# Five convolutions and a position bias: units 4 to 7 of x rounded in pairs, some of their passes on GpSimd, first tasks ordered by band

**Trace summary.** One profiled execution on the slowest core, in us unless ns is written; L12 is line 12 of the kernel. 1 busy time (PEld: TensorE's weight loads), 2 busy tenths in 40 slices (PEclk: granted clock), 3 DMA queues, 4 the chain that ended last, 5 costly groups with the idle time before them and its releaser, 6 DMA issues.

```text
span 445.2 us, 17332 instructions; the slowest of 8 cores (442.4 to 445.2 us)
## 1 busy us (share of the span) xinstructions
PE 419.1 (94%) x7816; PEld 169.7 (38%) x7816; DVE 287.1 (64%) x503; ACT 312.0 (70%) x501; POOL 125.1 (28%) x192
## 2 busy tenths in 40 slices
PE   0588999999999999999999999999999999999996
PEld 0233353343434344443443333443433333453452
DVE  5998899788667766676767766656764415141515
ACT  6988968899948769695878769695867244252830
POOL 0001250213504073242604163222805042142210
PEclk9989999999999999999999999999999999999999
DMA  8833311007060422406060422403020201101105
GB/s 192 263 102 90 105 50 49 3 4 191 4 189 5 92 102 56 138 3 190 4 192 3 112 84 52 141 4 119 3 96 3 97 2 48 51 33 68 63 36 190
DMA packets 14906, 35.94 MB, mean 81 GB/s; under 512 B 1648, under 2 KB 2416, under 8 KB 14832
## 3 DMA queue, kind: packets, MB, share of 16 engines
q1 hardware_dynamic: 14832, 34.83, 26.3%
HBM read 18.05 MB, written 16.78 MB: 78 GB/s over the span
## 4 chain that ended last, share of the span: by engine, by line
PE 91%; DVE 3%; DMA 2%; issue 1%; POOL 1%; ACT 1%; SPq 0%; DVEq 0%; POOLq 0%
PE psum L387 53%; PE psum L428 33%; PE psum L487 2%; PE psum L353 2%; DMA x_in<-in_x 2%; PE psum L330 1%; POOL t L1036 1%; DVE mag L792 1%; ACT t L610 0%; DVE mag L800 0%; DVE q L817 0%; PE psum L401 0%; POOL t L1045 0%; DVE t L851 0%; ACT dist L576 0%
## 5 line engine op out<-in xcount | busy, mean ns | idle before, releaser
L387 PE MATMUL psum<-t,w 64*64 64x512 f32 (+2 forms) x2112 | 230.3, 581 | 0.0
L428 PE MATMUL psum<-t,w 32*32 32x512 f32 (+3 forms) x4224 | 149.3, 580 | 2.3 <-ACT t L594 1.4
L387 PEld LDWEIGHTS psum<-t,w 64*64 64x64 f32 x2112 | 77.3, 132 | 144.2 <-issue 141.8
L1036 POOL TENSOR_SCALAR t<-t,cst 128x16 f32<-128x16 f32 (+3 forms) x96 | 49.2, 536 | 272.8 <-ACT t L610 202.4
L610 ACT ACTIVATE t<-psum,cst 128x1024 f32<-128x1024 f32 (+33 forms) x48 | 51.5, 1103 | 90.4 <-PE psum L387 49.4
L428 PEld LDWEIGHTS psum<-t,w 32*32 32x32 f32 x4224 | 70.7, 103 | 69.0 <-issue 50.1
L644 ACT ACTIVATE hid<-logs,cst,gain 128x64 f32<-128x64 f32 (+31 forms) x256 | 89.6, 451 | 1.7 <-PE psum L387 1.7
L890 DVE SCALAR_TENSOR_TENSOR o<-psum,b_out,t 128x256 f32<-128x256 f32 (+31 forms) x126 | 51.5, 480 | 48.0 <-issue 35.9
L867 DVE SCALAR_TENSOR_TENSOR t<-psum,cst,t 128x512 f32<-128x512 f32 x64 | 43.6, 744 | 32.3 <-PE psum L428 19.7
L851 DVE TENSOR_SCALAR t<-psum,cst 128x1024 f32<-128x1024 f32 (+16 forms) x25 | 23.1, 946 | 59.0 <-PE psum L387 33.6
L1067 POOL TENSOR_TENSOR t<-t,early 128x224 f32<-128x224 f32 (+23 forms) x48 | 35.0, 760 | 13.5 <-ACT early L624 13.4
(11 more groups left out here) (53 smaller groups left out, 207.0 us busy)
## 6 DMA issues: line engine op xcount, KB each, us to landing
out<-o SPq DMA_DIRECT2D x64, 256.0 KB, 3.9
x_in<-in_x SPq DMA_DIRECT2D x31, 516.0 KB, 6.9
w<-in_w SPq DMA_DIRECT2D x4, 192.0 KB, 7.1
x_in<-in_x SPq DMA_DIRECT2D x2, 258.0 KB, 3.9
raw<-in_w SPq DMA_DIRECT2D x1, 192.0 KB, 2.6
cst<-in_const SPq DMA_DIRECT2D x1, 152.5 KB, 10.7
```

The source lines that it names most:

```text
L387: mm = pe.matmul(put[HALF * z:HALF * (z + 1), 2 * band + p, lo:lo + n], big_w[lanes, band, dx], cols(src, lanes, 2 * band + z), start=begi ...
L428: mm = pe.matmul(put[at:at + QUAD, 2 * band + p, lo:lo + n], small_w[lanes, band, dx], cols(src, lanes, 2 * band + z), start=begin and dx ...
L1036: a = pool.tensor_scalar(edge, edge, cst[:, keep:keep + 1], None, ALU.mult)
```

**Starting point.**

| | before |
|---|---|
| time, median of 3 runs (lowest to highest) | 447.14 us (446.43 to 447.99) |
| the profiled execution's own time, span of its slowest core | 447.05 us, 445.2 us |
| spans of the 8 cores | 442.4 to 445.2 us |
| busy in the span: TensorE, VectorE, ScalarE, GpSimd | 94%, 64%, 70%, 28% |
| TensorE busy, 0 to 50 us | 34.3 us |
| TensorE busy, 100 to 200, 200 to 300, 300 to 400 us | 99.72, 99.72, 99.86 us |
| VectorE busy, 10 to 45 us | 31.0 us |
| one clip of a unit, one exponent of a unit (VectorE) | 0.42, 0.43 us |
| one read-out of band 1 of conv (0, 0) (VectorE), of band 0 (ScalarE) | 1.29, 1.11 us |
| one magnitude, sticky bit or sign of a unit (ScalarE) | 1.05 us |

**Task.**

```python
# x: (32, 16, 256, 256) float32
xq = posit_round(x, 8, 1); wq = posit_round(W, 8, 1)   # sign, clip to 2**-12..2**12, round to the bits the exponent leaves
x = conv3x3(xq, wq) + b                                # layer 0
x = conv3x3(relu(conv3x3(x, w1) + b1), w2) + b2 + x    # layers 1 and 2 of the kernel
x = conv3x3(relu(conv3x3(x, w1) + b1), w2) + b2 + x    # layers 3 and 4 of the kernel
# bias: log-distance of rows and columns through relu(nd * W1 + b1) @ W2 + b2
x = x + bias.transpose(2, 0, 1)[None]
```

**Patch.**

- VectorE rounds units 4 and 5 as one pair and 6 and 7 as another: each pass from the sticky bit to the placing covers 2,064 columns. Magnitudes and the rounding term of these units lie in the memory of `hid`, which is used only later.
- GpSimd makes the sticky bits of units 3 to 7 (a minimum with 1, where ScalarE took a sign) and clips units 4 to 7 (VectorE did).
- ScalarE reads out band 1 of conv (0, 0) and (0, 1) (VectorE did), band 0 as soon as it is finished.
- The first four tasks take their large tiles band by band, and the first five swap which tile size comes first.
- Warm-up: 3 rounds (4 before) after the subtraction of unit 2 (its placing before), half a round after the addition of unit 3, then one round ahead of each of conv (1, 0) (2 before), (0, 1) and (1, 1) (none before).
- Unit 2 is clipped, and its exponent taken, before the last two passes of unit 1. The parts of x lie one after another in memory, where they were columns of one array.

```diff
-FILLING = 4
+BY_VECTOR = 2, 3
 SHARED = 1
-WARM = (4, 2)
+WARM = (3, 1, 1, 1)
+POOL_LOWS = 3, 8
+POOL_CLIPS = 4, 8
+PAIRED = 4, 8
+BY_BAND = (0, 0), (1, 0), (0, 1), (1, 1)
+SWAPPED = 5
 RING_S = 8
 RING_Q = 12
...
+def small_first(l, i):
+    n = TURN[l, i]
+    return n % 2 == (0 if n < SWAPPED else 1)
...
+        hid = sb("hid", [P, 2, 2, 2, 4, WB], F32)
+        late = hid[:].rearrange("p c b o r w -> p (c b o r w)").bitcast(BF16)
+        late_big = late[:, 0:2 * XMAX]
+        late_mag = late[:, 2 * XMAX:6 * XMAX]
...
+        def over(tile, buf, n):
+            return tile[:].rearrange("p b n -> p (b n)")[:, buf * XMAX:buf * XMAX + n]
+        def magnitude_of(u, k=1):
+            n = length_of(u, k)
+            if is_paired(u):
+                return late_mag[:, (u - PAIRED[0]) * XMAX:(u - PAIRED[0]) * XMAX + n]
+            return over(mag, u % MBUFS, n)
...
+        def wait_for_unit(engine, u, units, on_pool, elsewhere):
+            first, end = units
+            if first <= u < end:
+                engine.wait_ge(on_pool, u - first + 1)
+            else:
+                engine.wait_ge(elsewhere, u + 1 - (end - first if u >= end else 0))
+        def wait_for_clipped(engine, u):
+            wait_for_unit(engine, u, POOL_CLIPS, pool_clipped, clipped)
+        def wait_for_sticky(engine, u):
+            wait_for_unit(engine, u, POOL_LOWS, pool_sticky_ready, sticky_ready)
...
-                sp.dma_start(x_in[:, k % XBUFS, 0:n1 - n0], x[:, n0:n1]).then_inc(x_landed[k % XBUFS], 16)
+                sp.dma_start(x_in[:, k % XBUFS, 0:n1 - n0], x[P * n0:P * n1].rearrange("(p n) -> p n", p=P)
+                             ).then_inc(x_landed[k % XBUFS], 16)
...
+                    by_band = [(0, 0), (1, 0), (0, 1), (1, 1)]
+                    for dx, band in by_band if (l, i) in BY_BAND else rounds(end):
...
+                        if end and l == 0 and (l, i) in BY_BAND and (dx, band) == (1, 0):
+                            mm.then_inc(conv0_band0_done, 1)
...
-                if TURN[l, i] % 2:
+                if small_first(l, i):
...
+                if (l, i) == (1, 0):
+                    keep_warm(1, WARM[1])
+                if (l, i) == (0, 1):
+                    wait_for_banks(l, i, 1)
+                    keep_warm(0, WARM[2])
+                if (l, i) == (1, 1):
+                    keep_warm(1, WARM[3])
...
-                    if l == 1 and i == 0:
-                        pe.wait_ge(read_out_band1[0], 1)
...
-            pe.wait_ge(q_ready, 3)
+            pe.wait_ge(rnd_ready, 3)
...
             keep_warm(0, WARM[0])
...
+            add_flat()
+            pe.wait_ge(tot_ready, 4)
+            keep_warm(0, 1, WCOLS // 2)
             pe.wait_ge(cleared, 1)
...
-                        pe.wait_ge(b_out_step, 2)
-                        keep_warm(1, WARM[1])
                     conv(l, i)
...
-                if u >= MBUFS:
+                if u >= MBUFS and not is_paired(u):
                     act.wait_ge(q_ready, u - MBUFS + 1)
...
+                if (0, c) in BY_BAND:
+                    act.wait_ge(conv0_band0_done, c + 1)
+                else:
+                    act.wait_ge(conv_done[0], c + 1)
                 if c >= 3:
...
+                if c not in BY_VECTOR and (0, c) not in BY_BAND:
                     act.activation(chunk_i(0, c)[:, 2:4], banks_by_row(0, c)[:, 2:4], ACT.Identity, bias=b[:, 0:1], scale=1.0
                                    ).then_inc(read_out_band1[0], 1)
+            def evacuate_aligned_band1(c):
+                act.wait_ge(conv_done[0], c + 1)
+                act.activation(chunk_i(0, c)[:, 2:4], banks_by_row(0, c)[:, 2:4], ACT.Identity, bias=b[:, 0:1], scale=1.0
+                               ).then_inc(read_out_band1[0], 1)
...
             magnitude(4)
             sign(3)
-            distance(4)
-            lower(4)
             act.wait_ge(consts_landed, 16)
             act.activation(flat[:], ml[:, 1:2], ACT.Relu).then_inc(flat_ready, 1)
+            act.activation(b_out[:, 0:1], b[:, 4:5], ACT.Identity, bias=ml[:, 2:3], scale=1.0).then_inc(b_out_step, 1)
             magnitude(5)
             sign(4)
-            lower(5)
+            magnitude(6)
+            distance(4)
+            distance(5)
             evacuate_aligned(0)
-            act.activation(b_out[:, 0:1], b[:, 4:5], ACT.Identity, bias=ml[:, 2:3], scale=1.0).then_inc(b_out_step, 1)
             act.wait_ge(b_out_step, 1)
             act.wait_ge(flat_done, 1)
             act.activation(b_out[:, 1:2], psum[:, 1, 0, 0:1], ACT.Identity, bias=b_out[:, 0:1], scale=1.0).then_inc(b_out_step, 1)
-            distance(5)
-            magnitude(6)
+            evacuate_aligned_band1(0)
+            magnitude(7)
             sign(5)
-            lower(6)
             distance(6)
-            magnitude(7)
+            distance(7)
             evacuate_shifted(1, 0)
             evacuate_aligned(1)
-            distance(7)
+            evacuate_aligned_band1(1)
             sign(6)
-            lower(7)
...
+                r0, r1 = PARTS[u - 1][0], PARTS[u + k - 2][1]
                 at = r0 % RING_Q + 1
-                if r1 > RING_Q:
+                if r1 > RING_Q + 1:
                     dve.wait_ge(conv_done[0], (r1 - RING_Q) // 4 + 1)
-                dve.tensor_tensor(q[:, :, at * PITCH:(at + r1 - r0) * PITCH], m.rearrange("p (s m) -> p s m", s=SLOTS),
-                                  c.rearrange("p (s m) -> p s m", s=SLOTS), ALU.mult).then_inc(q_ready, 1)
+                dve.tensor_tensor(q[:, :, at * PITCH:(at + r1 - r0) * PITCH].rearrange("p s (n m) -> p n s m", n=k),
+                                  m.rearrange("p (n s m) -> p n s m", n=k, s=SLOTS),
+                                  c.rearrange("p (n s m) -> p n s m", n=k, s=SLOTS), ALU.mult).then_inc(q_ready, k)
...
+            clip(2)
+            exponent(2)
             subtract(1)
             place(1)
-            clip(2)
-            exponent(2)
             sticky(2)
...
-            clip(4)
-            exponent(4)
             add(3)
             subtract(3)
             place(3)
-            precision(4)
-            shift(4)
-            sticky(4)
-            clip(5)
+            exponent(4)
             exponent(5)
-            add(4)
+            sticky(4, 2)
+            precision(4, 2)
+            shift(4, 2)
+            add(4, 2)
+            exponent(6)
+            subtract(4, 2)
+            exponent(7)
+            place(4, 2)
+            sticky(6, 2)
+            precision(6, 2)
+            shift(6, 2)
+            add(6, 2)
+            subtract(6, 2)
+            place(6, 2)
             dve.wait_ge(consts_landed, 16)
-            evacuate_first(0)
-            subtract(4)
-            place(4)
-            precision(5)
-            shift(5)
-            sticky(5)
-            clip(6)
-            exponent(6)
-            add(5)
-            subtract(5)
-            place(5)
-            precision(6)
-            shift(6)
-            sticky(6)
-            clip(7)
-            exponent(7)
-            evacuate_first(1)
-            add(6)
-            subtract(6)
-            precision(7)
-            place(6)
-            shift(7)
-            sticky(7)
-            add(7)
-            subtract(7)
...
+            def low_part(u):
+                pool.wait_ge(x_landed[(u - 1) % XBUFS], 16 * ((u - 1) // XBUFS + 1))
+                pool.wait_ge(odd_ready, u - 1)
+                pool.tensor_scalar(low[:, u % 2, 0:unit(u)[1]], half_of(u, 0), 1, None, ALU.min).then_inc(pool_sticky_ready, 1)
+            def clip(u):
+                m = magnitude_of(u)
+                pool.wait_ge(mag_ready, u + 1)
+                pool.tensor_scalar(m, m, LOWEST, HIGHEST, ALU.max, ALU.min).then_inc(pool_clipped, 1)
...
+            pool.wait_ge(exps_ready, 3)
+            low_part(3)
+            low_part(4)
+            clip(4)
+            low_part(5)
+            clip(5)
+            clip(6)
+            clip(7)
+            low_part(6)
+            low_part(7)
...
-    xs = [np.concatenate([stream[core][:, :, r0 + 1:r1 + 1].reshape(P, -1) for r0, r1 in PARTS], axis=1)
+    xs = [np.concatenate([stream[core][:, :, r0 + 1:r1 + 1].reshape(-1) for r0, r1 in PARTS])
           for core in range(NCORES)]
```

More of the change, by code:

```diff
@@ L171, in build_program @@
         logs = sb("logs", [P, BANDS, TABLE], F32)
-        hid = sb("hid", [P, 2, 2, 2, 4, WB], F32)
         x_landed = [sem(f"x_landed{n}") for n in range(XBUFS)]
@@ L182, in build_program @@
         clipped = sem("clipped")
+        pool_clipped = sem("pool_clipped")
         sticky_ready = sem("sticky_ready")
+        pool_sticky_ready = sem("pool_sticky_ready")
         odd_ready = sem("odd_ready")
@@ L202, in build_program @@
         last_band0_done = sem("last_band0_done")
+        conv0_band0_done = sem("conv0_band0_done")
         flat_ready = sem("flat_ready")
@@ L223, in unit, with length_of, is_paired, rounder @@
```

(150 more changed lines are left out.)

**Predicted.** TensorE was taken as the bound: 1.4 us at conv (0, 0) plus 2.7 ahead of conv (1, 0), a 0.7 cost and 0.7 return, less 0.1 for GpSimd, sum 4.0, giving 443.1 us, between 441.2 and 445.8.

**After the run.** Run time went up by 2.8%.

The changed kernel took 459.48 us (median; 459.03 to 460.46) against 446.99 us: a ratio of 1.0278, 95% interval 1.0263 to 1.0294. It is 12.5 us slower, where 443.1 was forecast. In a few executions of the kernel before and of two of the experiments one die was granted a lower clock and the time was 489 to 524 us; the ratios leave these out.

A forecast was written before the change was run, and what follows sets the result against it.

The forecast's parts named there:

- units 6 and 7 placed near 37 us: Start of the kernel: with four clips of 0.4 and two read-outs of 1.3 us off VectorE, placed near 37, ahead of need.
- The sum: The forecast's total gain before conv (2, 0): 4.0 us, starting it near 41.8 and reaching the end undiminished.
- this way to lose: GpSimd starved beside VectorE: nine passes at 3.5 us, units 6 and 7 near 48, about 451 us; chance of slower 0.06.
- Conv (0, 0) was to begin 1.4 us earlier: Kernel start: an earlier first warm-up and about half a round less begin conv (0, 0) near 20.6 instead of 22.06.
- GpSimd slowing VectorE: VectorE passes beside GpSimd work: 0.1 us taken off, from an addition of 0.89 us against the usual 0.70.
- a fall ahead of conv (1, 0): Lesser risk: TensorE's clock still falls in the gap ahead of conv (1, 0), for 1 to 1.5 us.
- The gap ahead of conv (1, 0): From conv (0, 0)'s end: 4.6 us shrinks to about 1.9 by earlier band read-outs and one warm-up round fewer, gaining 2.7.
- The 45.89 us at which conv (2, 0) started: Start of the third layer's first task before the change, from which the forecast counted; it was to become near 41.8.
- TensorE does set the time: Whole kernel: TensorE, busy 94% of the span, hardly stops after conv (2, 0) starts, so gains must come before it.

**Why the prediction was wrong.**

**The main cause: GpSimd's arithmetic is 2.7 to 3.6 times as long as a copy, and VectorE waits for it.** The kernel lost 12.5 us (447.0 to 459.5). With the nine GpSimd passes given back to ScalarE and VectorE and all else of the change kept it took 448.1 us, so 11.4 us are theirs. With the nine passes left in place, with every wait and width, and only turned into copies, it took 449.1 us: 10.4 us go with the length of the passes, not with the handing over. Measured alone on 1,032 columns, a copy took 1.04 us, a one-operation pass 2.83 and a two-operation pass 3.70; VectorE needs 0.43 for a clip, ScalarE 1.05 for a sticky bit. The nine passes took 31 us, almost in a row, and VectorE stood idle 10.3 us for them on every core. Over the eight cores the pixels that conv (0, 2) needs, units 6 and 7, were placed at 52.3 us in the median instead of 41.3, and conv (2, 0) started at 55.0 instead of 43.7. That is 11.3 us; the fallen clock behind it makes up about the rest.

**The step that failed: units 6 and 7 placed near 37 us.** The sum took away VectorE's four clips and two read-outs and charged nothing for where that work went, neither GpSimd's time nor a wait for it; these units were placed at 52.3 in the median. The GpSimd price that it looked at was a copy, 1.97 us for 2,064 columns, and a clip is not a copy. The trace before the change had a nearer one: a GpSimd addition of 480 columns took 1.13 us there, a copy of 516 columns 0.71. The prediction did name this way to lose, at 3.5 us a pass; the passes came to 3.5 us. But it named the wrong reason (starving beside a busy VectorE: with VectorE idle from 22.8 to 28.1 us a clip still took nearly 3.9 us) and gave being slower a chance of 0.06. It also priced it too low, at 451: it had units 6 and 7 placed near 48, 4 us too early, and left out the clock.

**Conv (0, 0) was to begin 1.4 us earlier, near 20.6.** Without GpSimd's passes that came true, at 20.0 us in the median against 21.3 before. With them it began at 23.1, 1.8 us later than before, and with copies in their place at 23.3. VectorE had not yet waited for a GpSimd pass by then. But several of its own passes had taken 0.7 to 0.85 us longer beside one, 2.4 us in all on three cores and 3.8 on five; these lengthenings are called holds here. By conv (2, 0) the kernel with copies was only 1.8 us behind the one without passes.

**GpSimd slowing VectorE was put at 0.1 us.** This rested on one row, an addition of 0.89 us beside a copy against 0.70. It was a hold, and holds come with every pass. Nine passes of the same forms added to the kernel before, read by nobody, cost 9.1 us: VectorE was held 0.7 to 0.85 us at the start of each pass, whichever kind of pass it was running, and once more near the end of clips if it ran a tensor-scalar pass then, 10.0 us in all, and TensorE's clock fell in the longer gaps. What holds cost depends on VectorE's slack: 9.1 us, clock included, in the order of the kernel before; with the nine copies in the order of the change they summed to 6.9 us, and the kernel took 1.0 us more than without passes. So holds and waits do not add up to 11.4 us by simple addition, and how much of the 11.4 is holds in the change itself is not settled. With the four clips alone given back VectorE waited for no pass, was held 6.4 us, and the time was 450.7 us, 2.6 above 448.1.

The Trainium skill, page "SBUF — State Buffer", section "Who interferes with whom", says that a VectorE instruction with two SBUF inputs contends with a GpSimd instruction that reads SBUF, and one in a two-port mode with any GpSimd instruction, and that the later one waits. The runs agree that both tensor-tensor passes and tensor-scalar passes, which have one input, are held; whether the latter ran in such a mode they do not show. The page also says that the shared ports are taken for the whole instruction; here VectorE ran at its usual 0.70 us in the middle of passes of 2.9 and 4.3 us and was held only 0.7 to 0.85 us at a time, and the measurement decides.

The Trainium skill, page "GPSIMD Engine Reference", section "4.1 Engine selection", calls one-input work on GpSimd roughly line-rate. The copy of 1.04 us for 1,032 columns fits that; the one-input passes with arithmetic, at 2.83 and 3.70 us, do not.

**The clock fell where the prediction feared it, and once more where it did not.** It feared a fall ahead of conv (1, 0), for 1 to 1.5 us, and left it out of the sum. The fall came on all eight cores, after an idle time of 6.5 us, and the large-tile products there took 4.3 to 5.4 us instead of 2.8; conv (0, 2) then waited 2.8 us for its pixels all the same. The fall that reached the end came later: behind those 2.8 us of idle time TensorE was granted 0.50 to 0.78 from 54 to 58 us on all eight cores, on one until about 63. With four warm-up rounds put into that idle time the clock stayed at 1.00 on all cores and the kernel took 457.9 us: the fall is worth 1.6 of the 12.5 us.

**The gap ahead of conv (1, 0) was to shrink from 4.6 us to 1.9.** In the change it grew to 7.2 on the core profiled: the read-out of conv (0, 0) stood on ScalarE behind the distance of unit 5, and that behind GpSimd's clip. Without GpSimd's passes conv (1, 0) still began at 26.1 us on a core where it had begun at 26.1 before. Reading out band 0 as it finishes helps only if ScalarE is free, and ScalarE first computed the distances of units 4 and 5, as the pairs need them together. On six of the eight cores the clock also fell in this gap of 3 us and more, and only they started conv (2, 0) later than 44.0. With the units taken one by one again, conv (1, 0) began at 24.4 on that core and the whole kernel took 446.7 us, no different from before (0.9991, 0.9977 to 1.0006). The pairs and their order thus cost about 1.3 us (448.1 to 446.7), the fallen clock included, and the bands, read-outs, warm-ups and the new layout of x together won nothing clear of noise. What each of them did was not tried.

**The account was drawn up on an unusual core.** The 45.89 us at which conv (2, 0) started came from the slowest core, the only one on which the second warm-up ran wholly at half clock, in 2.84 us; six others needed 1.52, and the median start was 43.7. At least 1.3 us of the forecast gain was loss that most cores did not have.

**What held:** TensorE does set the time from conv (2, 0) on. From its median start to the median span of the cores 399.8 us passed before, 399.9 without GpSimd's passes (444.7 less 44.8), and 401.0 in the change (456.0 less 55.0), where the clock fell: what the start loses or wins goes into the end undiminished.

**To carry to other kernels.**

Price moved work on the engine that receives it, by the same operation: a copy's row says nothing of arithmetic, and one pass in the trace can be 3.6 times another of the same size. Before giving GpSimd work beside a busy VectorE, count the passes twice, once as a serial chain against the moment at which each result is needed, and once as holds on VectorE, here 0.8 us for a copy and 1.1 to 1.3 for a pass with arithmetic. Draw up the account of a start on all cores, not on the slowest, and count any new idle time of TensorE as a possible fall of its clock.

**What the runs showed of the hardware.**

- GpSimd, 1,032 columns on 128 partitions, alone: copy 1.04 us (4 bytes) and 1.05 (2 bytes), one operation 2.83 at either width, two operations 3.70 (4 bytes only). Between copy and one operation the width makes no difference, the operation does.
- A GpSimd pass holds VectorE in short pieces: 0.7 to 0.85 us at its start, beside tensor-tensor and tensor-scalar passes alike, and about 0.8 near its end, seen only beside tensor-scalar passes (0.78 with clips; 0.77 to 0.84 with one-operation passes, in the change and in the run that kept only the sticky bits). Between them VectorE runs at its usual speed, and a VectorE read-out of PSUM during a clip kept its 1.27 us.
- A 2.8 us idle time of TensorE ahead of conv (0, 2) was followed by a granted clock as low as 0.50 on all eight cores; an idle time of 1.4 us ahead of conv (1, 1) in the kernel before was not. The length of the idle time alone does not tell: in the run without GpSimd passes two cores kept the clock at 1.00 behind 2.8 and 2.9 us, and in the kernel before two of eight lost it behind 1.8 and 2.1 us.
